# Local softmax of a conv-attention-experts kernel: the exponential per head pair on ScalarE, with the maximum as bias and the sum accumulated, in all batches; GpSimd's long pieces divided

**Trace summary.** The page is one execution under the profiler, slowest core; times in us unless marked ns, Lnnn a source line. Parts: engine busy times, 40 slices in busy tenths (PEclk is TensorE's granted clock), DMA queues, the critical chain, the costliest instruction groups (busy, mean ns, idle before and its releaser), DMA issues.

```text
span 1506.2 us, 27710 instructions
## 1 busy us (share of the span) xinstructions
PE 1356.3 (90%) x8416; PEld 1159.2 (77%) x8417; DVE 776.7 (52%) x2185; ACT 466.1 (31%) x904; POOL 558.2 (37%) x381
## 2 busy tenths in 40 slices
PE   6969998898989899868746999999989999999997
PEld 5866888577885789647635888888878888888886
DVE  4553777766788577845762333333323333333332
ACT  2323343334334244255402222222222222222222
POOL 1010330055300741055135622287677663832211
PEclk9999999999999999987857999999999999999999
DMA  7001100030001200240201411114333241121111
GB/s 204 1 29 29 41 2 1 29 98 29 1 29 56 71 1 1 85 98 19 95 28 36 114 29 28 29 22 112 99 111 102 45 113 29 25 32 26 27 15 19
DMA packets 69314, 73.72 MB, mean 49 GB/s; under 512 B 21216, under 2 KB 61536, under 8 KB 69184
## 3 DMA queue, kind: packets, MB, share of 16 engines
q1 hardware_dynamic: 43296, 53.66, 11.5%
q0 software_dynamic: 15680, 18.69, 7.5%
q10 hardware_dynamic: 10224, 0.08, 0.4%
HBM read 48.22 MB, written 18.30 MB: 44 GB/s over the span
## 4 chain that ended last, share of the span: by engine, by line
PE 66%; DVE 11%; POOL 7%; issue 5%; ACT 3%; DMA 2%; POOLq 2%; DVEq 0%; SPq 0%; ACTq 0%
PE ps L738 40%; PE ps L1176 3%; POOL expert_lists L661 3%; PE ps L978 3%; PE ps L847 2%; PE ps L811 2%; PE ps L812 2%; POOL WS L675 2%; PE ps L815 2%; PE ps L800 1%; PE ps L898 1%; PE ps L961 1%; PE ps L1153 1%; PE ps L1010 1%; POOL tb L617 1%
## 5 line engine op out<-in xcount | busy, mean ns | idle before, releaser
L738 PE MATMUL ps<-WS,XTh 128*128 x1136 | 390.0, 404 | 10.4 <-POOL WS L679 9.1
L2039 DVE TENSOR_TENSOR HB<-SA,ps 128x512 f32<-128x512 f32 x142 | 97.7, 688 | 398.6 <-ACT SA L1414 398.6
L738 PEld LDWEIGHTS ps<-WS,XTh 128*128 128x128 f32 x1136 | 215.6, 190 | 57.5 <-issue 11.9
L738 PE MATMUL ps<-WS,HTh 128*128 x1136 | 237.2, 292 | 1.3 <-POOL WS L679 1.0
L738 PE MATMUL ps<-WS,XTl 128*128 x568 | 225.8, 397 | 0.0
L1414 ACT ACTIVATE SA<-ps 128x512 f32<-128x512 f32 x142 | 84.9, 598 | 433.6 <-PE ps L738 433.6
L702 POOL DMA_INDIRECT out_tokens<-YB,YI x71 | 113.3, 1595 | 203.8 <-DVE YB L2049 155.0
L738 PEld LDWEIGHTS ps<-WS,HTh 128*128 128x128 f32 x1136 | 184.3, 189 | 1.7 <-issue 1.7
L661 POOL DMA_INDIRECT expert_lists<-ent,posi x64 | 61.6, 963 | 272.9 <-DVE posi L1875 254.9
L738 PE MATMUL ps<-WS,HTl 128*128 x568 | 159.5, 281 | 0.0
L738 PEld LDWEIGHTS ps<-WS,XTl 128*128 128x128 f32 x568 | 108.3, 191 | 18.8
(11 more groups left out here) (312 smaller groups left out, 2526.9 us busy)
## 6 DMA issues: line engine op xcount, KB each, us to landing
raw<-in_W SPq DMA_DIRECT2D x16, 1024.0 KB, 7.4
raw<-in_V SPq DMA_DIRECT2D x8, 1024.0 KB, 8.2
Vw<-loT SPq DMA_DIRECT2D x8, 640.0 KB, 5.9
xin<-in_x SPq DMA_DIRECT2D x4, 1024.0 KB, 5.0
xb<-in_xtok SPq DMA_DIRECT2D x4, 1024.0 KB, 6.9
out_tokens<-tb SPq DMA_DIRECT2D x3, 1024.0 KB, 4.5
normed_rows<-Vw SPq DMA_DIRECT2D x3, 1024.0 KB, 7.0
EN<-expert_lists ACTq DMA_DIRECT2D x71, 1.0 KB, 1.7
```

The costliest lines, as they stand in the source:

```text
L738: mm = pe.matmul(to, left[l], right[r], start=(k == 0 and n == 0), stop=(k == last and n == 2))
L2039: dve.tensor_tensor(HB[:, h, :], SA[:, h, :], psums[h][:, 512:1024], ALU.mult).then_inc(hb_done, 1)
```

**Old kernel.**

| what | value |
|---|---|
| runs | 1513.98, 1513.96, 1508.86 us; median 1513.96 |
| profiled execution | 1508.0 us, its span (first to last instruction) 1506.2 us |
| TensorE busy | 1356.3 us, 90% of the span |
| VectorE, ScalarE, GpSimd busy | 776.7, 466.1, 558.2 us |
| mean granted TensorE clock | 0.960 |

**Computes.**

```python
scores = jnp.einsum('bhqd,bhkd->bhqk', q, k) * SCALE
mask = jnp.abs(pos[None, :] - pos[:, None]) > WIN // 2
scores = jnp.where(mask[None, None], -jnp.inf, scores)
aw = jax.nn.softmax(scores, axis=-1)
local = _merge(jnp.einsum('bhqk,bhkd->bhqd', aw, v))
local = _ln(local, ln_l_w, ln_l_b)
```

**Patch.** The local softmax of batches 0 to 2 takes the form that batch 3 has: VectorE writes the negated maximum, ScalarE takes four exponentials per block with it as bias and accumulates the sums, GpSimd's subtraction and VectorE's sum go. GpSimd's `xb` add is divided into two halves of 128 x 1024, at steps 8 and 12 of `full`, and its `tb` add into two halves at consecutive steps of `mix`; whoever waits for them waits for the half. The 16 scatter DMAs of a batch are spread over four steps of `route` (over two steps for each of the two parts of the last batch), and the letters r in `TURN` and `LAST_TURN` follow. Loading the next `xb` waits for both halves of `tb`.

```diff
-    return [step for j in range(ROUTES[b]) for step in ([], [f"rk{j}"], [])]
+    return [step for j, part in enumerate(parts(b)) for step in [[], [f"rk{j}"]] + [[]] * (len(part) // 2)]
...
-TURN = "ttmmfmtfmmrfrrfmfmmfmmfmfmffmmfmmmmmmmmmmmmmfmmfmmmfmmmmmmfmmmftmfmfmmmtmfmffmfmftmfmfttffttfftftfftttftt"
+TURN = "ttmmfmtfmmrfrrfmrfmrmfrmmfmfmffmmfmmmmmmmmmmmmmfmmfmmmfmmmmmmfmmmftmfmfmmmtmfmffmfmftmfmfttffttfftftfftttftt"
...
             def load_tokens(b):
-                sp.wait_ge(tb_biased, b)
+                sp.wait_ge(tb_biased, b * 2)
...
                     if k == 8:
                         pool.wait_ge(xb_loaded, b * 16 + 16)
-                        pool.tensor_tensor(xb[:, :, :], xb[:, :, :], ob[:, :].unsqueeze(1).to_broadcast([P, NT, C]), ALU.add).then_inc(xb_ready, 1)
+                        pool.tensor_tensor(xb[:, 0:NT // 2, :], xb[:, 0:NT // 2, :], ob[:, :].unsqueeze(1).to_broadcast([P, NT // 2, C]), ALU.add).then_inc(xb_ready, 1)
+                    if k == 12:
+                        pool.tensor_tensor(xb[:, NT // 2:NT, :], xb[:, NT // 2:NT, :], ob[:, :].unsqueeze(1).to_broadcast([P, NT // 2, C]), ALU.add).then_inc(xb_ready, 1)
...
-                def sub(i):
-                    k = i % 4
-                    if b == B - 1:
-                        return
-                    pool.wait_ge(lmax_ready, b * NB + (i + 1))
-                    pool.tensor_tensor(Ls[:, k], Ls[:, k], lmx[:, k].unsqueeze(2).to_broadcast([P, PAIRS, KB]), ALU.subtract).then_inc(lsub_ready, 1)
...
-                pool.tensor_tensor(tb[:, :, 0:C], xb[:, :, :], outb[:, :].unsqueeze(1).to_broadcast([P, NT, C]), ALU.add).then_inc(tb_biased, 1)
-                yield
-                yield
-                sub(0)
-                sub(1)
-                yield
-                yield
-                sub(2)
-                sub(3)
+                pool.tensor_tensor(tb[:, 0:NT // 2, 0:C], xb[:, 0:NT // 2, :], outb[:, :].unsqueeze(1).to_broadcast([P, NT // 2, C]), ALU.add).then_inc(tb_biased, 1)
+                yield
+                pool.tensor_tensor(tb[:, NT // 2:NT, 0:C], xb[:, NT // 2:NT, :], outb[:, :].unsqueeze(1).to_broadcast([P, NT // 2, C]), ALU.add).then_inc(tb_biased, 1)
+                yield
+                yield
+                yield
                 norm(0)
                 norm(1)
...
-                    yield
+                        if t % 2:
+                            yield
...
                 def local_exp(i):
                     k = i % 4
-                    if b < B - 1:
-                        act.wait_ge(lsub_ready, b * NB + (i + 1))
-                        act.activation(Ls[:, k], Ls[:, k], ACT.Exp).then_inc(lexp_ready, 1)
-                    else:
-                        act.wait_ge(lmax_ready, b * NB + (i + 1))
-                        for r in range(PAIRS):
-                            ins = act.activation(Ls[:, k, r, :], Ls[:, k, r, :], ACT.Exp, bias=lmx[:, k, r:r + 1], accum_out=lsm[:, k, r:r + 1])
-                        ins.then_inc(lexp_ready, 1)
+                    act.wait_ge(lmax_ready, b * NB + (i + 1))
+                    for r in range(PAIRS):
+                        ins = act.activation(Ls[:, k, r, :], Ls[:, k, r, :], ACT.Exp, bias=lmx[:, k, r:r + 1], accum_out=lsm[:, k, r:r + 1])
+                    ins.then_inc(lexp_ready, 1)
...
-                    if i == 0:
-                        dve.wait_ge(xb_ready, b + 1)
+                    if i % (NT // 2) == 0:
+                        dve.wait_ge(xb_ready, b * 2 + i // (NT // 2) + 1)
...
-                    dve.tensor_reduce(lmx[:, k], Ls[:, k], AX.X, ALU.max, negate=(b == B - 1)).then_inc(lmax_ready, 1)
+                    dve.tensor_reduce(lmx[:, k], Ls[:, k], AX.X, ALU.max, negate=True).then_inc(lmax_ready, 1)
...
-                    if b < B - 1:
-                        link(dve.tensor_reduce(lsm[:, k], Ls[:, k], AX.X, ALU.add))
                     dve.reciprocal(lrc[:, k], lsm[:, k]).then_inc(lrec_ready, 1)
```

More of the change, by code:

```diff
@@ L106 @@
 FIRST = "fmmmfmmfmmmmmmfmffmmfmmfmmfmfmfmmfmfmmmmfmmfmmmffmmmmmfmmfmmmmtmmmffmmttfmmffmfmttffttftffttfttffttf"
-TURN = "ttmmfmtfmmrfrrfmfmmfmmfmfmffmmfmmmmmmmmmmmmmfmmfmmmfmmmmmmfmmmftmfmfmmmtmfmffmfmftmfmfttffttfftftfftfttftt"
-LAST_TURN = "ttmmmrtrmrmmmmmmmmmmmmmmmmmmmmmmmmtmmmmmmmmtmmmtmmtmtttmmmtmmttrmmmmmtrtrttttttrrr"
+TURN = "ttmmfmtfmmrfrrfmrfmrmfrmmfmfmffmmfmmmmmmmmmmmmmfmmfmmmfmmmmmmfmmmftmfmfmmmtmfmffmfmftmfmfttffttfftftfftfttftt"
+LAST_TURN = "ttmmmrtrmrmmrmmrmmrmmmmmmmmmmmmmmmmmmtmmmmmmmmtmmmtmmtmtttmmmtmmttrmmmmmtrtrrttttttrrrr"
 ORDER = "f" * (8 + 3 * NT + 2) + FIRST + TURN + TURN + LAST_TURN
@@ L422, in build @@
         lmax_ready = sem("lmax_ready")
-        lsub_ready = sem("lsub_ready")
         lexp_ready = sem("lexp_ready")
@@ L631, in mix @@
                         yield
-                    if i + 4 < NB:
-                        sub(i + 4)
                     if i + 2 < NB:
@@ L1064, in route @@
                     yield
-                    yield
+                    for _ in range(n // 2):
+                        yield
             steps = woven(f=full, m=mix, t=finish, r=route)
@@ L1785, in combine @@
                 def combine(t):
-                    if t == 0:
-                        dve.wait_ge(tb_biased, b + 1)
+                    if t % (NT // 2) == 0:
+                        dve.wait_ge(tb_biased, b * 2 + t // (NT // 2) + 1)
                     ps = take(f"U{t}")
```

**Forecast.** TensorE, busy 90% of the span, was taken as the bound, so only its waits count. Batches 1 and 2 give 3.3 us each: 1508.0 - 6.6 = 1501.4, plus 5.96 to the runs' median, 1507.4; range 1500 to 1513.5.

**Effect.** Change in run time: -0.38%.

After: 1506.28 us, the median of 8 runs (1504.63 to 1511.23). Before, in the same comparison: 1512.77, the median of 8 (1508.01 to 1514.72). The ratio is 0.9962, 95% interval 0.9949 to 0.9975: 5.7 us faster, 3.8 to 7.7. The forecast was 1507.4, within 0.5% of the run before, and the time lies there.

The account below looks back on a forecast made before the run.

Parts of the forecast that it names:

- S2: TensorE step starting batches 1 and 2: starts 3.0 us ahead, at full clock; 4.4 us gained were nothing else late.
- What is late next: `xb`'s half add, then L4's drain, which `qk` waits for: limits the gain to 3.3 us in batches 1 and 2 each.
- KM and VM: VectorE products at the batch start: held by GpSimd's half add, they end 0.75 us after it, and O0's drain follows.
- Rival A: VectorE is not held by GpSimd's half add: 8.2 us gained, 1505.8 us; chance 0.17.
- Batch 0: L12 waits 0.94 us more for LP4's copy behind an exponential; batch set at zero, between 0.9 lost and 0.5 won.
- The clock: Six matmuls at S2 ran at half clock, 1.46 us too long; counted as won back within the 4.4.
- Scatters, `tb`, the exponentials: Scatters and `tb` divided: zero, -0.3 to +0.9 us a batch, LT0 still waits 8.6; exponentials 1.45 us a block against 0.52.
- the cover: ScalarE's idle times hide nearly all of the exponentials' extra 45 us in 48 blocks; without it all 45 would be lost.
- B: Part of the cover fails, three or four more copies behind exponentials cost 0.94 us each: gain about 3, 1511 us; chance 0.15.
- C: ScalarE's exponentials bound the block loop, costing 15 us less the 6.6 gain: slower, 1522 us; chance 0.07.
- The sum: Whole kernel: 6.6 us gained, 3.3 in each of batches 1 and 2, the other terms at zero.
- D: S2 starts early, but all is lost at LT0 through slow scatters and later `xb`: gain near 1, 1513 us; chance 0.06.

Follow-up runs that it names:

- experiment 5: After, but in batches 1 and 2 all 16 scatters stand ahead of the two halves of `tb`; 1504.27 us, 0.9945 of before.
- experiment 1: Before with the new local softmax in all batches, the `xb` and `tb` adds and the scatters undivided; 1510.39 us, 0.9987 of before.
- experiment 4: After, but VectorE makes KM and VM straight from PSUM in one instruction each; 1504.62 us, 0.9958 of before.
- experiment 6: After with the old local softmax in batch 0 alone; 1508.17 us, 0.9978 of before.
- experiment 2: After with the old local softmax in batches 0 to 2, only adds and scatters divided; 1512.76 us, 0.9995 of before.
- experiment 3: After, but in batch 0 ScalarE copies LP4 before the exponential of block 12 instead of behind it; 1507.51 us, 0.9970 of before.
- experiment 7: After, but scatters go two DMAs at a time between the next batch's norms, `xb`'s first half added one step earlier; 1497.61 us, 0.9896 of before.
- experiment 8: experiment 7 with batch 0's old local softmax and KM and VM made straight from PSUM; 1498.33 us, 0.9907 of before.
- experiment 9: experiment 7 with the old local softmax in batches 0 to 2; 1498.51 us, 0.9916 of before.

**Why the prediction was right, and where it was not.**

**S2.** Right. It starts 0.53 us behind T0's end (0.5 forecast), at clock 1.00, and at the step behind it (LT0, 344.81) TensorE was 4.34 us ahead of before on equal terms (4.4 forecast).

**What is late next.** The mechanism was right, `xb`'s half add and then L4's drain, with `qk` waiting 2.30 (1.5 or more forecast). The size was off, 2.57 instead of 3.3 in batch 1 and 2.54 in batch 2. The term that was mis-sized is the end of the half add. It was to end 2.21 us earlier than the whole add and in batch 1 ended 0.89 earlier: the load of `xb` took 6.5 us instead of 5.5, `tb` ended 0.16 later and the add took 2.52 instead of 2.35, 1.32 in all. In batch 2 it was 0.95 in all, 0.7 of it the load. I had taken the distance from `tb` to the add as fixed when the scatters moved closer to it; experiment 5 put it back, and 2.96 and 3.34 came.

**KM and VM.** The hold is there (experiments 1 and 4), but which product it takes depends on when the add comes: not KM's first, as forecast, but VM's last in batch 1 and KM's second in batch 2. I had the drain 0.84 behind the half add's end. In batch 1 it stood 0.26 behind, and this gave 0.58 back: 3.31 - 1.32 + 0.58 = 2.57. In batch 2 it stood 0.66 behind: 3.31 - 0.95 + 0.18 = 2.54. That the two batches gained the same is chance. In experiment 5, with the add early again, KM is held in both batches and the drain stands 0.86 behind, as forecast. Rival A (no hold) would have been worth some 0.1 in batch 1 and 0.5 in batch 2 (experiment 4), not 0.8 a batch.

**Batch 0.** L12 lost 0.96 (0.94 forecast), and the batch stands at zero where the clock holds. Where it doesn't, it loses up to 1.6, with the old softmax too (experiment 6); that case was missing from the range of this term.

**The clock.** Counted as a gain at S2, and not as a price of the waits that were to come. In after one stretch at 0.53 behind `qk` took 1.4 of batch 1's 2.57 back (TensorE's lead over before shrank by that between 353.7 and 361 us).

**Scatters, `tb`, the exponentials.** LT0 of batch 3 waits 8.74 (8.6 forecast). ScalarE's exponentials of all four batches are 256 pieces and 92.2 us in after, 0.36 each, as batch 3's were before:

```profile
L1310 ACT ACTIVATE shared<-shared,lmx 128x96 f32<-128x96 f32 x256 | 92.2, 363 | 16.1 <-DVE lmx L1628 16.1
```

The prediction says that the trace shows no overlap of successive instructions here. It does, between each piece and the read of its sum:

```profile
338.18 0.36 ACT L1310 ACTIVATE shared<-shared,lmx 128x96 f32<-128x96 f32 x1
338.44 0.19 ACT L1310 ACTIVATION_READ_ACCUMULATOR shared<-shared,lmx 128x1 f32 x1
338.54 0.36 ACT L1310 ACTIVATE shared<-shared,lmx 128x96 f32<-128x96 f32 x1
```

The read begins 0.10 before its piece ends and ends 0.09 after the next has begun, so with the read between them the pieces come 0.36 apart and a block takes 1.44 (1.45 forecast).

ScalarE's busy time rose by 48.5 us (466.1 to 514.6; some 40 forecast), and beside L12 no wait of TensorE for ScalarE grew by more than 0.1: the cover held, so rivals B and C fell. VectorE's fell by 21.0 and not 26, mostly because the held products count as busy (KM and VM 3.17 instead of 1.21 in each of two batches); GpSimd's fell by 35.6 (39 forecast).

**The sum.** The waits give -2.57 - 2.54 and about 0 to +1.6 for batch 0, with -1.4 to +1.4 for a stretch of lower clock more or less: -3.5 to -5.1 without those, and 5.7 measured with an interval from 3.8. The forecast of 6.6 lay inside the interval, with one term too large and one left out. That it lay so near is luck in part: in batch 1 the late load and VM's place in the hold offset each other. D's pattern (`xb` comes later) was there in part: 0.7 to 1.0 us a batch of it, not all.

**What to carry to other kernels.**

A wait that a change removes is worth the distance to the next late operand on the same path, so follow that one too and change both together: here two halves that show no clear gain alone became 5.7 us. Ask of a slow queue what stands ahead in it before changing the work that waits: with the scatters moved behind the norms (and the pieces divided, and `xb` added a step earlier) the kernel came out 15.7 us below before with one softmax and 12.7 with the other. When scatters or other transfers move closer to a load, the load's own time is no constant.

**What the runs showed of the hardware.**

A load of 1 MB that landed 5.4 to 5.8 us after its issue took 6.0 to 6.8 when four indirect scatters had been issued some 2.4 us ahead of it (before, experiments 1 and 5 against after, experiments 2, 3, 4 and 6). Scatters are not alone in this: behind four plain transfers of 1.5 MB in all it took 8.8 to 9.5 (experiments 7 to 9).

Not every wait of TensorE brought the lower clock. At the starts of batches 1 and 2, a stretch at 0.50 began at the end of or just behind all six waits of 3.2 to 4.1 us (before, experiments 1 and 2). Of the waits of 1.4 to 2.3 us such a stretch followed all five in batch 1 and none of the five in batch 2 (after, experiments 3 to 6). None followed a wait of 0.8 or less there (experiments 7 to 9). From experiment 1's and 5's stretches:

```profile
352.50:355.90 3.40, 3.40 (x18) 3.18 (x20) 1.09 (x4) 1.54 (x8) 0.82 (x1) 0.50 0.00 0
526.60:530.00 3.40, 3.40 (x20) 3.01 (x19) 1.18 (x3) 1.44 (x8) 0.83 (x1) 0.50 0.00 0
```
```profile
353.50:356.90 3.40, 3.40 (x18) 3.18 (x18) 1.05 (x4) 1.54 (x8) 0.83 (x1) 0.50 0.00 0
524.60:528.00 3.40, 3.29 (x29) 3.01 (x30) 2.33 (x7) 1.54 (x8) 0.83 (x1) 1.00 0.00 0
```

So two waits of like length in one execution differ by 1.4 us in what follows. What decides which of these waits brings a stretch stays open.
